# Decay factors issued further ahead, merged PSUM copies and fewer semaphore waits in an eight-core selective-scan layer

## What was changed

Seven things are changed.

- `apump`: the allowance added to the assumed time is 10 us at every step. Before, it was 12 us in the first 12 steps of a round, 8 us in the last ones, and none in between or in the blocks. The condition that was an assertion in the blocks now ends the loop at every step.
- `xn_f` is one tile for each parity, and its 8 ScalarE copies for a tile of 128 time steps become one of 128x1024.
- In setup, the 8 VectorE copies of a transposed weight block become one.
- `wt` leaves out a wait on a semaphore for which the same engine has already waited for as high a value; VectorE does the same for waits on its own semaphore (`vsw`).
- Some pairs of waits change their order.
- The epilogue of a channel block (`emit_epi`) is put in behind scan 7 of the next block and not behind scan 3.
- A counter of the waits at build time; it issues nothing.

```diff
         def wt(eng, chain_id, key):
             val = M_in.get(key, 0)
             if val > 0:
+                wt_stat[0] += 1
+                hk = (id(eng), chain_id)
+                if wait_hi.get(hk, 0) >= val:
+                    wt_stat[1] += 1
+                    return
+                wait_hi[hk] = val
                 eng.wait_ge(CH[chain_id].sem, val)
...
                     if nr == 128:
-                        for k in range(DCH):
-                            VCH(v.tensor_copy(
-                                wstT[j % 4][:, k * 128:(k + 1) * 128],
-                                pT1[:, k * 128:(k + 1) * 128]))
+                        VCH(v.tensor_copy(wstT[j % 4][:, 0:1024],
+                                          pT1[:, 0:1024]))
...
+            def vsw(val):
+                if val > v_hi[0]:
+                    v_hi[0] = val
+                    v.wait_ge(VCH.sem, val)
...
                             cn = clip_n.get((G - HR) // 4, 0)
                             if cn > 0:
-                                v.wait_ge(VCH.sem, cn)
+                                vsw(cn)
...
-                        if n == 3 and k >= 1:
+                        if n == 7 and k >= 1:
                             if cS == 0 and k == 1:
                                 pass
                             elif cS == 0 and k == 2:
...
                 def apump(block=False, skip=False):
                     B = bnd[ak[0]]
                     if block:
-                        B2 = bnd[min(ak[0] + 3, len(bnd) - 1)]
-                    elif ak[0] < 12:
-                        B += 12.0
-                    elif ak[0] >= len(bnd) - 10:
-                        B += 8.0
+                        B2 = bnd[min(ak[0] + 3, len(bnd) - 1)] + 10.0
+                    else:
+                        B2 = B + 10.0
                     ak[0] += 1
                     if skip:
                         return
                     while dqi[0] < len(dq):
                         gn = dq[dqi[0]]
-                        if block:
-                            if (gn - 3) * SCAN_NS > B2:
+                        if True:
+                            if (gn - (3 if block else 6)) * SCAN_NS > B2:
                                 break
                             q = gn - DAR
                             req = max(q - HR, 16 * (q // 16) - 1)
-                            assert req < 0 or (req - 3) * SCAN_NS <= B,                                 (w, ak[0], gn, req)
-                        elif (gn - 6) * SCAN_NS > B:
-                            break
+                            if req >= 0 and (req - 3) * SCAN_NS > B:
+                                break
                         emit_da(gn)
                         dqi[0] += 1
...
-                            for k in range(DCH):
-                                ACH(sc.activation(
-                                    xn_f[P][k][:, (t - 1) * 128:t * 128],
-                                    pT1[:, k * 128:(k + 1) * 128],
-                                    AF.Identity))
+                            ACH(sc.activation(
+                                bass.AP(xn_f[P], (t - 1) * 128,
+                                        [[DCH * TC, 128], [TC, DCH],
+                                         [1, 128]]),
+                                bass.AP(pT1, 0,
+                                        [[1024, 128], [128, DCH], [1, 128]]),
+                                AF.Identity))
```

More of the change, by code:

```diff
@@ L13 @@
 NCORES = 8
+WT_STAT = [0, 0]
 BLOC = 2
@@ L104, in build_core @@
         out_tm = [sb(f"out_tm{i}", [128, D], F32) for i in range(2)]
-        xn_f = [[sb(f"xnf{p}_{k}", [128, TC], F16) for k in range(DCH)]
-                for p in range(2)]
+        xn_f = [sb(f"xnf{p}", [128, DCH * TC], F16) for p in range(2)]
         xin = [[sb(f"xin{p}_{k}", [128, TC], F16) for k in range(DCH)]
@@ L155, in mark @@
             M_out[key] = chain.n
+        wait_hi = {}
+        wt_stat = WT_STAT
+        wt_stat[0] = wt_stat[1] = 0
         def wt(eng, chain_id, key):
@@ L547, in emit_sigma @@
                     sbank = [pS, pS2][k % 2]
+                    wt(te, "v", ("scan", cS * 128 + gn))
                     if n == 0 and cS * 8 + k >= 2:
                         wt(te, "v", ("epiy", cS * 8 + k - 2))
-                    wt(te, "v", ("scan", cS * 128 + gn))
                     TCH(te.matmul(sbank[:, :], eye16[:, :], h_sl(gn),
@@ L585, in _ @@
                                           w_ffn[k][:, m * 128:(m + 1) * 128],
-                                          xn_f[P][k][:, :], start=False,
+                                          xn_f[P][:, k * TC:(k + 1) * TC],
+                                          start=False,
                                           stop=(k == DCH - 1)))
@@ L591, in _ @@
                         pump()
-                        wt(te, "a", ("aoev", cO * 8 + 7))
                         if g >= 1:
                             wt(te, "a", ("pto", g - 1))
+                        wt(te, "a", ("aoev", cO * 8 + 7))
                         for k in range(DCH):
@@ L641, in _ @@
                                           rin[slot][:, k * 128:(k + 1) * 128],
-                                          xn_f[P][k][:, :], start=(k == 0),
+                                          xn_f[P][:, k * TC:(k + 1) * TC],
+                                          start=(k == 0),
                                           stop=(k == DCH - 1)))
@@ L686, in _ @@
                         pump()
+                        if cP * 8 + k >= 2:
+                            wt(te, "a", ("dln", cP * 8 + k - 2))
                         if k < 2:
                             wt(te, "a", ("inev", cP * 16 + 14 + k))
-                        if cP * 8 + k >= 2:
-                            wt(te, "a", ("dln", cP * 8 + k - 2))
                         TCH(te.matmul(bank[:, :],
@@ L710, in _ @@
         def _(v):
+            v_hi = [0]
+            def vsw(val):
+                if val > v_hi[0]:
+                    v_hi[0] = val
+                    v.wait_ge(VCH.sem, val)
             wt(v, "g", ("prep_gp",))
@@ L728, in _ @@
                     if nr == 128:
-                        for k in range(DCH):
-                            VCH(v.tensor_copy(
-                                wstT[j % 4][:, k * 128:(k + 1) * 128],
-                                pT1[:, k * 128:(k + 1) * 128]))
-                    else:
-                        for k in range(DCH):
-                            VCH(v.tensor_copy(
-                                wstT[j % 4][:, k * 128:k * 128 + 16],
-                                pT1[:, k * 128:k * 128 + 16]))
+                        VCH(v.tensor_copy(wstT[j % 4][:, 0:1024],
+                                          pT1[:, 0:1024]))
+                    else:
+                        VCH(v.tensor_copy(
+                            bass.AP(wstT[j % 4], 0,
+                                    [[1024, 128], [128, DCH], [1, 16]]),
+                            bass.AP(pT1, 0,
+                                    [[1024, 128], [128, DCH], [1, 16]])))
                 elif wname == "w_out":
@@ L774, in _ @@
             for k in range(DCH):
-                v.wait_ge(VCH.sem, acl[k])
+                vsw(acl[k])
                 VCH(v.tensor_scalar(a_cols[k][:, :], a_cols[k][:, :], -0.01,
@@ L791, in emit_epi @@
                 if ep2_n[0] > 0:
-                    v.wait_ge(VCH.sem, ep2_n[0])
+                    vsw(ep2_n[0])
                 ey = VCH(v.tensor_mul(y_s[:, :], sbank[:, :],
@@ L799, in emit_epi @@
                     wt(v, "g", ("attn", (cS - 1) * 8 + 7))
-                v.wait_ge(VCH.sem, ey)
+                vsw(ey)
                 ep2_n[0] = VCH(v.scalar_tensor_tensor(
@@ L817, in _ @@
                             if cn > 0:
-                                v.wait_ge(VCH.sem, cn)
+                                vsw(cn)
                         if gn == 0 and last_clip[0] > 0:
-                            v.wait_ge(VCH.sem, last_clip[0])
+                            vsw(last_clip[0])
                         init = 0.0 if ci == 0 else c_(carry[k], n)
@@ L826, in _ @@
                         if n % 4 == 3:
-                            v.wait_ge(VCH.sem, s_n)
+                            vsw(s_n)
                             base = (gn - 3) % HR
@@ L995, in _ @@
                     wt(sc, "t", ("xntr", g))
[L996 to L999, removed]
+                    ACH(sc.activation(
+                        bass.AP(xn_f[P], (NTT - 1) * 128,
+                                [[DCH * TC, 128], [TC, DCH], [1, 128]]),
+                        bass.AP(pT1, 0,
+                                [[1024, 128], [128, DCH], [1, 128]]),
+                        AF.Identity))
                     mark(("xnev", g), ACH)
```

## What the kernel has to compute

```python
xn = layernorm(x)                                  # x: (16, 2048, 1024) fp32
x_and_res = xn @ in_proj_w.T + in_proj_b           # 2048 columns
x_in, res = silu(x_and_res[..., :1024]), x_and_res[..., 1024:]
ssm = x_in @ x_proj_w.T + x_proj_b                 # 16 + 1024 + 1024 columns
dlt_raw, Bm, Cm = ssm[..., :16], ssm[..., 16:1040], ssm[..., 1040:]
delta = clip(softplus(dlt_raw @ dt_proj_w.T + dt_proj_b), 1e-5, 0.1)
A = clip(-exp(A_log), -5.0, -0.01)                 # (1024, 16)
# over the 2048 time steps, for each of 1024 channels and 16 states:
#   dA = exp(A * dt);  h = clip(h * dA + Bt * dt * xt, -100, 100)
#   y  = sum over the 16 states of h * Ct + D * xt
attn = (y * silu(res)) @ out_proj_w.T + out_proj_b
# a complex linear layer whose two 512 x 512 weights are built from small factors
ffn = concat(xr @ Wr.T - xi @ Wi.T, xr @ Wi.T + xi @ Wr.T)   # xr, xi: halves of xn
out = x + attn + ffn
```

## Where the time went without the edit

| what | value |
|---|---|
| time, median of 2 runs (lowest, highest) | 2537.16 us (2520.59, 2553.74) |
| the profiled execution's own time | 2522.91 us |
| its span, slowest core | 2521.1 us |
| busy share of the span: PE (TensorE) / DVE (VectorE) / ACT (ScalarE) / POOL (GpSimd) | 54% / 64% / 51% / 23% |
| chain of waits by engine: PE, DVE, issue, ACT, DMA | 35%, 22%, 14%, 14%, 8% |
| granted TensorE clock, slowest core | 0.722 of full |
| one ScalarE copy of 128x1024 fp16 out of PSUM (line 926) | 1021 ns |
| one VectorE copy of 128x128 fp16 out of PSUM in setup (line 730), 256 of them | 216 ns |

### Its profile

The page is one execution under the profiler, slowest core; times in us unless marked ns, Lnnn a source line. Parts: engine busy times, 40 slices in busy tenths (PEclk is TensorE's granted clock), DMA queues, the critical chain, the costliest instruction groups (busy, mean ns, idle before and its releaser), DMA issues.

```text
span 2521.1 us, 24256 instructions; the slowest of 8 cores (2489.7 to 2521.1 us)
## 1 busy us (share of the span) xinstructions
PE 1354.4 (54%) x5104; PEld 530.9 (21%) x5104; DVE 1611.0 (64%) x1831; ACT 1288.6 (51%) x2215; POOL 592.3 (23%) x570
## 2 busy tenths in 40 slices
PE   1224826374827764565647672676256644757345
PEld 1111312120312221221212231222122221213002
DVE  3440043289935895579845993589458974799990
ACT  0005474265555654665565655575566546655541
POOL 0000312252120423025120612062203321061101
PEclk9999756575757666686768775887577776868557
DMA  5652315410022102220112102220212021201002
GB/s 158 182 132 84 100 34 71 42 55 1 17 84 68 63 5 76 62 80 17 59 59 76 43 15 86 72 63 9 92 51 68 17 76 59 84 17 42 26 0 67
DMA packets 106901, 152.08 MB, mean 60 GB/s; under 512 B 53232, under 2 KB 53240, under 8 KB 106760
## 3 DMA queue, kind: packets, MB, share of 16 engines
q1 hardware_dynamic: 97128, 120.10, 15.9%
q0 software_dynamic: 6176, 19.93, 3.9%
q10 hardware_dynamic: 3456, 10.52, 1.3%
HBM read 124.26 MB, written 26.25 MB: 60 GB/s over the span
## 4 chain that ended last, share of the span: by engine, by line
PE 35%; DVE 22%; issue 14%; ACT 14%; DMA 8%; POOL 6%; SPq 1%; DVEq 1%; ACTq 0%; POOLq 0%
DVE h_buf L822 18%; PE pM L674 6%; PE pS L551 5%; PE pM L640 5%; PE pO L579 5%; ACT da L882 5%; PE pO L640 4%; DMA xr_t<-x 4%; PE pO L584 4%; POOL out_tm L467 2%; PE pO L674 2%; ACT xnf L989 1%; ACT L882 1%; POOL wf L395 1%; PE pT L513 1%
## 5 line engine op out<-in xcount | busy, mean ns | idle before, releaser
L822 DVE TENSOR_TENSOR_SCAN h_buf<-da,cr,Bu 128x512 f16<-128x512 f16 x768 | 1033.0, 1400 | 362.6 <-ACT da L882 136.3
L882 ACT ACTIVATE da<-dlt,ac 128x512 f16<-128x512 f16 x1024 | 701.4, 722 | 372.4 <-DVE h_buf L822 370.0
L551 PE MATMUL pS<-h_buf,eye 128*128 128x512 f16 x1024 | 453.7, 494 | 483.8 <-DVE h_buf L822 470.2
L822 DVE TENSOR_TENSOR_SCAN h_buf<-da,Bu 128x512 f16<-128x512 f16 x256 | 331.0, 1346 | 230.2 <-ACT da L882 168.3
L448 POOL TENSOR_TENSOR Bu<-y_s,sres 128x512 f16<-128x512 f32 x64 | 122.6, 1915 | 982.8 <-DVE y_s L801 982.8
L551 PEld LDWEIGHTS pS<-h_buf,eye 128*128 128x128 f16 x1024 | 110.3, 109 | 772.6 <-issue 741.0
L674 PE MATMUL pM<-xin,rx 128*128 128x512 f16 (+1 forms) x832 | 220.8, 416 | 0.0
L640 PE MATMUL pM<-xnf,rin 128*128 128x512 f16 x512 | 167.3, 487 | 1.8 <-ACT xnf L997 1.8
L579 PE MATMUL pO<-Bu,wo 128*128 128x512 f16 x512 | 137.7, 418 | 3.5 <-POOL Bu L448 3.5
L467 POOL TENSOR_TENSOR out_tm<-otm,xr_t 128x1024 f32<-128x1024 f16 x32 | 74.1, 2314 | 265.9 <-ACT otm L926 159.6
L640 PE MATMUL pO<-xnf,rin 128*128 128x512 f16 x512 | 131.3, 405 | 8.4 <-DMA rin<-wt_in 8.4
(11 more groups left out here) (89 smaller groups left out, 1552.1 us busy)
## 6 DMA issues: line engine op xcount, KB each, us to landing
rin<-wt_in SPq DMA_DIRECT2D x128, 256.0 KB, 2.6
rx<-wt_x SPq DMA_DIRECT2D x128, 256.0 KB, 2.6
x_t<-x SPq DMA_DIRECT2D x32, 512.0 KB, 4.6
xr_t<-x POOLq DMA_DIRECT2D x32, 512.0 KB, 4.7
y<-out_tm SPq DMA_DIRECT2D x32, 512.0 KB, 3.6
wt_in<-rin SPq DMA_DIRECT2D x16, 256.0 KB, 2.1
wt_x<-rin SPq DMA_DIRECT2D x16, 224.0 KB, 3.3
x_t<-w_in ACTq DMA_DIRECT2D x4, 512.0 KB, 3.4
```

Source lines behind the costliest of these rows:

```text
L551: TCH(te.matmul(sbank[:, :], eye16[:, :], h_sl(gn), start=(n == 0), stop=(n == NST - 1)))
L822: s_n = VCH(v.tensor_tensor_scan(h_sl(gn), da_r[gn % DAR][:, :], Bu[P][k][:, :], init, op0=ALU.mult, op1=ALU.add))
L882: ACH(sc.activation(da_r[gn % DAR][:, :], dlt[Ps][k][:, :], AF.Exp, scale=c_(a_cols[k], n)))
```

## Timing with the edit

New time over old: 0.9036, so faster.

| what | before | after |
|---|---|---|
| time, median (lowest, highest) | 2511.61 us of 8 runs (2503.11, 2553.74) | 2269.19 us of 9 runs (2263.34, 2325.23) |
| ratio to before, 95% interval | 1 | 0.9036 [0.9016, 0.9056] |
| profiled span, slowest core | 2521.1 us | 2263.1 us |
| instructions on that core | 24256 | 22151 |

The medians are those of all runs, while the ratios leave out the runs in which the cores of one die ran at a lower clock, so a ratio can differ a little from the quotient of two medians. The kernel became 242 us faster, about twice the 117 us that the forecast of 2420 us took off its 2537 us. The groups by line, VectorE, of the kernel after, are these (busy, mean ns, idle before and its releasers).

A forecast was written before the change was run, and what follows sets the result against it. The prediction took the order of issue, not any engine, to bound the rounds. Factor waits 100 us, epilogue 10, merged copies 5 to 10 and setup 5 were summed as 117 to 122 us off 2537: about 2420 us, range 2330 to 2515.

The forecast's parts named there:

- the mechanism: In-projection: TensorE, sums ahead of projections, stands 4.43 us for a scan waiting 6.87 us for a burst's first factor.
- the share of the waits that is won: Factor waits in a round: of 40 us, 14 us won in each of 7 rounds, 100 us in all.
- the gap in the layer norm: Layer norm: a scan's 14.41 us wait, read as one for a decay factor, should shrink with factors issued earlier.
- the later epilogue's 10 of 54 us: Epilogue of a channel block, put in later: may win 10 of the 54 us it waits on GpSimd.
- setup: Setup, before the rounds: wins perhaps 5 us.
- The merged copies for the layer norm: ScalarE copies of a tile merged: 0.4 us won for each of 32 tiles, 5 to 10 us on the path.
- The other side: ScalarE stands at early factors: 4 us more at four bursts in 7 rounds, about 2650 us; slower by over 2%: 0.08.

## Afterwards

### Why the prediction was right in its mechanism and wrong in its size

The forecast was 2420 us, with 2330 to 2515 as its range; the kernel took 2269.2 us, 0.9036 [0.9016, 0.9056] of the time before.

**The main cause.** ScalarE's decay factors for the scan, which in the in-projection come in bursts before every fourth group, are issued up to 10 us, or about 8 scans by the table's 1.30 us, earlier. With 10 us of allowance added in those bursts alone (with the second condition that ends the loop in the diff; without an allowance in the bursts it left the in-projection at 63.2 us), the kernel before fell from 2516.1 to 2328.9 us, 0.927 [0.922, 0.932], and an in-projection from 62.2 to 39.6 us at the same 157 matmuls. The whole of the change but the new rule for factors came to 2463.5 us, with the in-projection at 62.3 us.

**Right: the mechanism.** The direction was no luck. The prediction said that the order of issue bounds the rounds, and that TensorE, whose sums are in program order ahead of its projections, stands for a scan that waits for the first factor of a burst. Giving the bursts one assumed step of lead (2.16 us) and not 10 took half of the gain, 2414.7 against 2504.0 us, and halved the waits at the bursts: the scan's 6.87 us became 2.6 to 4.1 us and TensorE's 4.43 us 1.7 to 2.5 us. A cause with a threshold would have given all or nothing.

**The step that failed: the share of the waits that is won.** The prediction put the waits at 40 us a round (four at the bursts of 6.5 us and a gap of 14 us in the layer norm) and counted 14 us as won, because the ring holds only 8 factors and a burst still brings 6 or 7. Rounds fell from 271.4 to 233.7 us, by 37.7 us: in the round that was cut into stages 24.7 us of it lie in the in-projection, whose four waits the prediction had put at 26 us, 8.5 us in the first part of the second projection with the delta steps, for which it had no term, and none in the layer norm. The reason given was true and did not matter: bursts still bring 6 to 8 factors, but a ring that is full a block earlier has VectorE at work through the 9 us of a block, four evictions and two table loads included, and TensorE's next sums find their scans done. Of 41 waits of scans for factors (304.6 us), 5 are left, 6 us beside the first scan of the program; five more, of 6.2 us in all, name an in-projection matmul and are probably such waits too. I had counted how much a burst brings in, when the question was how long a wait the lead covers: 10 us against 6.5 us of wait. (The terms of the sum, 100, 10, 5 to 10 and 5 us, also add up to 120 to 125 us and not to 117 to 122; that changed nothing.)

**What came on top: TensorE's busy time.** The prediction had no term for it. After a stand of 4.43 us the next eight matmuls of TensorE took up to 3.62 us, where it hadn't stood 1.89 us. Without the stands the 157 matmuls of an in-projection took 35.0 us of busy time in place of 41.5, at a granted clock of 0.97 and not 0.86, a mean of the full level (2.4 GHz) and the lower one (1.2 GHz): 6.4 of the 24.7 us won there. The other 18.3 us are stands that fell away.

**Read rightly, counted wrongly: the gap in the layer norm.** The prediction took the 14.4 us before a scan there for a wait for a factor, though the profile named TensorE's transposes, and counted it among what might be won. With factors issued at every tile, no wait that names the transposes (87.6 us in six before) is left. But the scans wait for sums instead, 6 to 12 us at each tile, and the stage takes 70.6 us as against 70.2. That sums held up behind the transposes stay was said in the prediction; the scans' waits for sums grew from 159.3 to 213.9 us. With the new allowance at all steps but the bursts the kernel took 2484.6 us, 0.987 [0.982, 0.992] of before; its gain lay in the second projection and the delta steps (38.7 in place of 44.2 us), not in the layer norm.

**Wrong: the later epilogue's 10 of 54 us.** That wait of VectorE for GpSimd is one single wait of 54.4 us in the list of waits, once in the program and not in every round; it is 54.7 us after. A total in a group's row should have been read with its count. So with the 305 us of idle time that end with a decay factor: 124.3 us of it are one wait, that of the program's first scan. What the later epilogue did win lies elsewhere: with the new rule for factors alone VectorE's epilogues waited 81.1 us for sums, with the whole change and every wait issued 4.7 us.

**Wrong: setup.** Five us were counted; the first load of the layer norm behind it starts at 192.20 us, before at 191.83. The copies of the transposed blocks fell from 36.7 to 22.1 us of busy time, but VectorE's casts behind them wait for their loads for 72.9 us in all and not 52.7.

**Missed: the waits left out.** The prediction gave them nothing. With every wait issued again the changed kernel took 2290.0 us, 20.8 us more, as the pace of VectorE where it is the bound says too: 22.88 and not 22.57 us for 16 scans. The merged copies for the layer norm, forecast at 5 to 10 us, can't be judged by themselves: together with the later epilogue and the order of waits they are worth some 1.3%, the step from 2322.9 us with the new rule alone (0.9251 [0.9208, 0.9294] of before) to 2290.0 us with the whole change but every wait issued (0.9126 [0.9076, 0.9175]).

**The other side** that the prediction named, ScalarE standing at early factors while projections wait for it, is seen in small: TensorE's wait for ScalarE before the second projection's matmuls into one bank pair rose from 0 to 23.9 us in the whole program, while that into the other pair fell from 41.1 to 16.4 us. ScalarE itself stood less at its factors for a scan to free their slots, 307.8 us (267.8 and one wait of 40.0) and not 370.0. The price of 4 us a burst was not paid.

### What to carry to other kernels

Where engines with fixed program order feed one another in a ring, look for the same wait at the head of every burst, and size the lead by the length of that wait, not by the number of slots or by what one burst brings (here leads of 2.16 and 10 us were tried against waits of 6.5 us, and none between); buffers are of no use that the order of issue doesn't fill in time. The Trainium skill says in "Perfetto Trace Analysis", Optimization Strategy, that a gap that repeats on the engine that should be saturated can mean too little SBUF or PSUM for the next tile; here the gap repeated at every burst, and with the same 8 factor tiles and 8 slices an earlier place in the program order removed it. Read a total of idle time together with its count and its longest wait before counting it once a round.

### What the runs showed of the hardware

- A wait for a semaphore value that the same engine has already waited past is not free: with such waits issued again, 1660 instructions more on the slowest core (23811 against 22151), the changed kernel took 2290.0 us (0.9126 [0.9076, 0.9175] of before) and not 2269.2 (0.9036 [0.9016, 0.9056]), and VectorE, where nothing held it up, 0.31 us more for 16 scans.
- Merging 8 copies of 128x128 fp16 out of PSUM into one of 128x1024 took a tile from 1.42 to 1.00 us on ScalarE and from 1.15 us (36.7 us for 32 tiles) to 0.69 us on VectorE, 60 and 65 ns for each instruction saved. The Trainium skill gives about 51 ns for ScalarE and 125 ns for VectorE as the overhead of one instruction on PSUM ("Perfetto Trace Analysis", Optimizing Scalar/DVE Operations): ScalarE agrees with it roughly, VectorE saved half of that.
- The mean scan grew from 1400 to 1438 ns in the group of 768, though its shapes and number are the same. In the timeline of the kernel after, four scans at the start of the delta steps, GpSimd idle for most of them, and four while it works on tensors without a gap, took this long:

```profile
1480.06 4.57 DVE L839 TENSOR_TENSOR_SCAN h_buf<-da,Bu 128x512 f16<-128x512 f16 x4
...
1484.97 6.75 DVE L839 TENSOR_TENSOR_SCAN h_buf<-da,Bu 128x512 f16<-128x512 f16 x4
```

The rise from 4.57 to 6.75 us was there before the change as well (the scans of such a stretch took up to 8.25 us for four); what in it is GpSimd's doing was not tried.
